# The guard of the last row's second norm moves into ScalarE's square root

## The chip, the cores and the metric

The kernel runs on one core of a Trainium2 chip, as one program. A core has five engines that run their own instruction streams and wait for each other by semaphores: TensorE (PE in the profile; PEld is its weight load), VectorE (DVE), ScalarE (ACT), GpSimd (POOL) and SyncE (SP), the last of which only issues transfers here. The metric is the time of one execution on the device in microseconds, as a median over runs.

## The reference

Eight rows of 750 tokens with 128 channels pass a small tokenizer network, which warps each row to 375 tokens, then a linear attention block and a routed feed-forward layer, both with a residual. What matters here is the end of a row:

```python
def _layernorm(x, axis=-1, eps=1e-05):
    m = jnp.mean(x, axis=axis, keepdims=True)
    v = jnp.var(x, axis=axis, keepdims=True)
    return (x - m) / jnp.sqrt(v + eps)
...
    h = h + _L0_attn_ref(_layernorm(h, axis=-1), ...)
    h = h + _L0_ffn_ref(_layernorm(h, axis=-1), ...)
```

In the feed-forward layer each normalized token goes to the expert with the largest of 16 logits, as long as its place among that expert's tokens, counted over all rows in order, is below a capacity; the expert's output (or the token itself) is weighted by the softmax probability of its choice.

## The kernel before

A row's 375 tokens lie as 3 groups of 125 partitions (GJ = 3, TP = 125) by 128 channels; a statistic of each token is a tile of 125 by 3. The order of every engine's work is written out by hand, call by call, for rows 0 to 7. A call's helper waits for counters of other engines (`after(engine, counter, row, n)`), and its last instruction raises a counter of its own.

The second norm of a row (the one ahead of the feed-forward layer) goes as follows. VectorE's `moments2` takes the statistics of the three groups (L2061) and aggregates them to mean and variance in `mv2` (L2065, three instructions, the last of which raises `c_mv2`), and then adds the guard EPS to the three variances (L2070, into `rs3`, raising `c_var2`). For rows 0 to 6 GpSimd raises the sum to the power -0.5 (L545). For the last row, ScalarE takes its square root (`own_root3`, L727) and VectorE the reciprocal (`own_norm3`, L2078). `normal2` then normalizes (L2098, three instructions), TensorE turns the tokens (L1383), ScalarE copies them to `W1f` (L640), and TensorE computes the logits (L1393), to which VectorE adds a bias (L2105).

Rows 6 and 7, the last two, don't go through the scatter and gather that rows 0 to 5 take. For each expert, VectorE's `own_tokens` (L2208) masks the row's tokens by their choice, and TensorE's `dense` multiplies them by that expert's weights (L1477), adding up in PSUM. `own_tokens` of row 6 are still running when the last row's norm is due, so they stand between its steps: this is VectorE's order there.

```python
            moments2(7, 6)
            own_tokens(6, 8)
            own_norm3(7, 6)
            normal2(7, 6)
            own_tokens(6, 9)
            ...
            own_tokens(6, 14)
            take_logits(7, 6)
            own_tokens(6, 15)
            route(7, 6)
            spread_choice(7)
            own_counts(7, 6)
            own_experts(7)
```

`spread_choice` copies each token's choice over the channels (L2173), `own_counts` copies the running count per expert (L2083) and adds the row's three groups to it (L2087), and `own_experts` compares the turned choice with the experts' numbers (L2201), behind which the 16 `own_tokens` of the last row follow. `finish_row` (L2222) weights the outputs of each row, and SyncE and ScalarE write them out.

In the same microseconds GpSimd fetches the outputs of rows 0 to 5 by indirect DMAs whose descriptors it makes itself (L573, 18 of them, in the order of rows 1, 3, 4, 0, 2, 5). At the start, GpSimd fills the constant tiles, each of which raises `s_const`; who needs them waits for `N_CONST`.

Of the kernel before, what the change touches and what calls it, by code (L numbers as in the profile page):

```python
# [15 lines left out]
ALU = mybir.AluOpType  # L16
ACT = mybir.ActivationFunctionType
# [14 lines left out]
def after(eng, counted, b, k):  # L32

    eng.wait_ge(counted.sem, counted.count(b, k))


def audio_tower(nc, x, x_t, W1, b1, W2, b2, W3, b3, norm_w, w_qkv, mem_kv, w_out, b_out, out_norm_w,
# [24 lines left out]
    EPS = 1e-5  # L62
    ROOT_C = float(C) ** 0.5
    LAST = B - 1
# [5 lines left out]
    with ExitStack() as ctx:  # L70
        def sb(name, shape, dt=F32):
            return ctx.enter_context(nc.sbuf_tensor(name, shape, dt))
# [4 lines left out]
        def sem(name):  # L77
            return ctx.enter_context(nc.semaphore(name))
# [16 lines left out]
        tri_b = sb("tri_b", [TP, TP], BF16)  # L95
        neg_g = sb("neg_g", [TP, G])
        m_half = sb("m_half", [TP, GJ])
        euler = sb("euler", [TP, TJ])
        rank = sb("rank", [TP, E])
        rank_e = sb("rank_e", [TP, 1])  # L100
# [78 lines left out]
        mv2 = sb("mv2", [TP, GJ, 2])  # L179
        rs3 = sb("rs3", [TP, 2, GJ])  # L180
# [51 lines left out]
        s_const = sem("s_const")  # L232
# [239 lines left out]
        def _(pool):  # L472
# [25 lines left out]

            pool.iota(rank_e[:], pattern=[[0, 1]], base=E, channel_multiplier=-1,
                      allow_small_or_imprecise_dtypes=True).then_inc(s_const, 1)  # L500
            pool.memset(m_half[:], -0.5).then_inc(s_const, 1)
            pool.memset(euler[:], float(np.e)).then_inc(s_const, 1)
            pool.memset(sx[:], 0.0).then_inc(s_const, 1)
# [3 lines left out]
            pool.memset(xl[:, 0:1].bitcast(F32), 0.0).then_inc(s_const, 1)  # L507
            pool.wait_ge(s_const, N_CONST)

# [128 lines left out]
        def _(act):  # L638
# [83 lines left out]
                nc.scalar.activation(rs2[:, 1], rs2[:, 0], ACT.Sqrt).then_inc(c_rt2.sem, 1)  # L722

            def own_root3(b, prev):
                after(act, c_var2, b, 1)
                after(act, c_xf, prev, 1)
                nc.scalar.activation(rs3[:, 1], rs3[:, 0], ACT.Sqrt).then_inc(c_rt3.sem, 1)  # L727

            def route_exp(b, prev):

# [430 lines left out]
            take_qt(7, 6, 2)  # L1161
            own_root2(7, 6)
            own_root3(7, 6)
            take_xft(7, 6)
            route_exp(7, 6)
# [7 lines left out]
        def _(pe):  # L1173
# [32 lines left out]
            def layer2_first(j, ks):  # L1206

                _, cols = half_cols(j)
                for k in ks:
                    pe.wait_ge(s_w2l, k + 1)  # L1210
                    if k < 2:
                        pe.wait_ge(s_h1l, 1)
                    else:
                        after(pe, c_h1l, 0, 1)
                    hi, lo = h1h[:, k, 0, cols], h1l[:, k, 0, cols]
                    ps = psB[j][0:TP, :]
                    mm(ps, lo, W2h[:, k, :], start=k == 0, stop=False)
                    mm(ps, hi, W2l[:, k, :], start=False, stop=False)
                    last = mm(ps, hi, W2h[:, k, :], start=False, stop=k == HK - 1)
                if HK - 1 in ks:  # L1220
                    last.then_inc(c_l2.sem, 1)
# [185 lines left out]
            def setup():  # L1407

                pe.wait_ge(s_wr, 16 * N_WR)
                pe.wait_ge(s_const, N_CONST)  # L1410

# [444 lines left out]
        def _(dve):  # L1856
            vec = nc.vector
# [8 lines left out]
            def split_weights():  # L1866
# [4 lines left out]
                vec.tensor_tensor(Wql[:], Wqf, Wqh[:], ALU.subtract).then_inc(s_prep, 1)  # L1871
                dve.wait_ge(s_const, N_CONST)
                dve.wait_ge(s_prep, N_PREP)
# [78 lines left out]
            def moments1(b, prev):  # L1952
# [3 lines left out]
                after(dve, c_bn, b, 3)  # L1956
                dve.wait_ge(s_const, N_CONST)
                for j in range(GJ):
# [99 lines left out]
            def moments2(b, prev):  # L2058
                after(dve, c_h2, b, 1)
                for j in range(GJ):  # L2060
                    vec.bn_stats(st2[:, j, :], h2[:, j, :]).then_inc(c_bn2.sem, 1)  # L2061
                after(dve, c_bn2, b, 3)
                dve.wait_ge(s_const, N_CONST)
                for j in range(GJ):
                    last = vec.bn_aggr(mv2[:, j, :], st2[:, j, :])  # L2065
                last.then_inc(c_mv2.sem, 1)
                after(dve, c_mv2, b, 1)
                if prev is not None:
                    after(dve, c_rs3, prev, 1)
                vec.tensor_scalar(rs3[:, 0], mv2[:, :, 1], EPS, None, ALU.add).then_inc(c_var2.sem, 1)  # L2070

            def own_norm2(b, prev):
                after(dve, c_rt2, 0, 1)
# [233 lines left out]
            bias2(2, 1, 1)  # L2307
            residual(0, None)
            moments2(0, None)
            bias2(2, 1, 2)  # L2310
            normal2(0, None)
# [38 lines left out]
            bias2(3, 2, 1)  # L2350
            residual(1, 0)
            moments2(1, 0)
            bias2(3, 2, 2)
            normal2(1, 0)
# [38 lines left out]
            bias2(4, 3, 1)  # L2393
            residual(2, 1)
            moments2(2, 1)
            bias2(4, 3, 2)
            normal2(2, 1)
# [241 lines left out]

TP = 125  # L2640
TJ = 6
N_CONST = 14
N_WR = 11
N_PREP = 8

# [30 lines left out]
```

## Time and profile before

| what | value |
|---|---|
| time, median of 3 runs | 391.16 us (390.75 to 391.23) |
| profiled execution, time | 391.2 us |
| profiled execution, span from first to last instruction | 389.5 us |
| busy: TensorE, VectorE, ScalarE, GpSimd | 374.1, 333.7, 226.0, 111.9 us |
| granted TensorE clock over the span | 0.995 of full speed |

The span is that of one execution; its time holds 1.7 us more, around the program. Busy times are sums over the whole and overlap each other; what one instruction is worth depends on whether the engine behind it waits.

### The profile page before, as it was taken

Reading aid. Unit: us, or ns where it says so; the run is one execution under the profiler, and the core shown is the slowest. Engines: PE = TensorE matmul, PEld = TensorE weight load, DVE = VectorE, ACT = ScalarE, POOL = GpSimd, SP = SyncE. Lnnn points to the kernel's source line nnn. Section 1 sums busy time; section 2 is a strip of 40 time slices with the busy share of each in tenths; the row PEclk is TensorE's granted clock in tenths of the full one; section 3 lists DMA queues with packets and bytes.
Section 4 is the critical chain, followed back from the end, with each engine's and each line's share of the span. In section 5 each row is a group of like instructions: output and inputs, shape, how many; then the busy total and the mean of one; then the engine's idle time right before and its main releaser. Section 6 shows DMA issues by size and latency. Waiting matters only on the chain.

```text
span 389.5 us, 7890 instructions
## 1 busy us (share of the span) xinstructions
PE 374.1 (96%) x2702; PEld 326.8 (84%) x2702; DVE 333.7 (86%) x916; ACT 226.0 (58%) x432; POOL 111.9 (29%) x136
## 2 busy tenths in 40 slices
PE   8999899999999999999999999999999999999993
PEld 8887788888889888888888888888888889988993
DVE  5687869969897999799998989799998994898996
ACT  5653369627981699249943895279815662684300
POOL 6111301031152216221424033314121520206880
PEclk9999999999999999999999999999999999999997
DMA  7767003002000020002000200100000044151116
GB/s 225 194 206 266 2 1 85 3 0 80 8 20 3 9 80 18 6 0 85 8 16 1 85 3 22 48 0 14 9 2 0 9 114 104 53 153 31 41 44 170
DMA packets 16406, 21.58 MB, mean 55 GB/s; under 512 B 4930, under 2 KB 11928, under 8 KB 15934
## 3 DMA queue, kind: packets, MB, share of 16 engines
q1 hardware_dynamic: 12398, 18.30, 16.0%
q0 software_dynamic: 2880, 2.35, 2.5%
q10 hardware_dynamic: 1088, 0.42, 0.4%
q8 instruction: 22, 0.36, 0.4%
q14 instruction: 18, 0.15, 0.1%
HBM read 14.40 MB, written 6.62 MB: 54 GB/s over the span
## 4 chain that ended last, share of the span: by engine, by line
PE 61%; DVE 16%; ACT 11%; issue 8%; POOL 3%; DVEq 0%; POOLq 0%; ACTq 0%
PE psB L1233 7%; PE psB L1235 7%; PE psB L1234 7%; PE psC L1260 6%; PE psC L1371 4%; PE psC L1178 4%; PE psC L1179 4%; PE psC L1180 4%; DVE A L1941 2%; ACT h2b L670 2%; ACT L670 2%; ACT ek L712 2%; PE psC L1351 2%; PE psC L1483 1%; DVE A L1944 1%
## 5 line engine op out<-in xcount | busy, mean ns | idle before, releaser
L1233 PE MATMUL psB<-W2h,h1l 128*125 128x512 f32 x184 | 74.5, 405 | 0.0
L1234 PE MATMUL psB<-W2l,h1h 128*125 128x512 f32 x184 | 72.5, 394 | 0.0
L1235 PE MATMUL psB<-W2h,h1h 128*125 128x512 f32 x184 | 72.5, 394 | 0.0
L670 ACT ACTIVATE h2b<-h2b 125x512 f32<-125x512 f32 x48 | 29.8, 627 | 31.0 <-DVE h2b L1896 30.8
L1235 PEld LDWEIGHTS psB<-W2h,h1h 128*125 128x125 f32 x184 | 34.1, 185 | 8.5
L1234 PEld LDWEIGHTS psB<-W2l,h1h 128*125 128x125 f32 x184 | 34.2, 186 | 7.0
L1233 PEld LDWEIGHTS psB<-W2h,h1l 128*125 128x125 f32 x184 | 34.1, 185 | 6.9
L1896 DVE TENSOR_TENSOR h2b<-psB,b2r 125x512 f32<-125x512 f32 x48 | 32.7, 685 | 5.1 <-PE psB L1235 5.0
L653 ACT ACTIVATE h<-psA,b1c 128x376 f32<-128x376 f32 x60 | 33.2, 580 | 6.2 <-PE psA L1180 4.7
L1903 DVE CUSTOM_DVE_ANT_0 h2b<-h2b,W3r 125x512 f32<-125x512 f32 x48 | 32.2, 683 | 1.5 <-ACT h2b L670 1.4
L516 POOL TENSOR_TENSOR dx<-xt 125x640 f32<-125x640 f32 x8 | 12.9, 1617 | 63.8 <-PE psC L1260 53.0
L1260 PE MATMUL psC<-dx,A 125*125 125x128 f32 x252 | 29.4, 275 | 0.8 <-DVE A L1944 0.6
L1260 PEld LDWEIGHTS psC<-dx,A 125*125 125x125 f32 x252 | 28.0, 188 | 2.4 <-DVE A L1944 2.4
L563 POOL DMA_INDIRECT slot_x<-xf,idx_s x18 | 27.4, 1520 | 9.2 <-DVE idx_g L2140 4.6
L1885 DVE TENSOR_TENSOR h1l<-h,h1h 128x1504 fp32r<-128x1504 f32 x15 | 26.1, 1739 | 1.9 <-ACT h1h L640 1.8
L556 POOL TENSOR_TENSOR cnt<-cnt,oh 125x16 bf16<-125x16 bf16 x21 | 6.8, 322 | 64.6 <-DVE oh L2127 63.5
L524 POOL TENSOR_TENSOR sg<-euler,sg 125x6 f32<-125x6 f32 x7 | 9.4, 1341 | 54.4 <-DVE sg L1910 54.3
L640 ACT ACTIVATE xh<-psC 128x375 fp32r<-128x375 f32 x7 | 3.4, 483 | 36.3 <-PE psC L1272 36.3
L640 ACT ACTIVATE h1h<-h 128x1504 fp32r<-128x1504 f32 (+1 forms) x17 | 23.9, 1405 | 0.1
L1371 PE MATMUL psC<-m,qT 128*125 128x128 f32 x192 | 22.5, 273 | 1.0 <-ACT qT L640 0.8
L1371 PEld LDWEIGHTS psC<-m,qT 128*125 128x125 f32 x192 | 21.6, 188 | 1.4 <-DVE m L2027 1.4
L1178 PE MATMUL psA<-xTl,W1h 128*128 128x376 f32 x59 | 22.4, 380 | 0.3 <-ACT h L653 0.2
(285 smaller groups left out, 965.2 us busy)
## 6 DMA issues: line engine op xcount, KB each, us to landing
xTf<-in_x_t SPq DMA_DIRECT2D x16, 187.5 KB, 2.5
xt<-in_x SPq DMA_DIRECT2D x8, 336.0 KB
slot_x<-eb_parts SPq DMA_DIRECT2D x2, 960.0 KB, 11.2
basef<-in_L_tok_W SPq DMA_DIRECT2D x4, 256.0 KB, 5.1
ewT<-in_expert_t SPq DMA_DIRECT2D x1, 1024.0 KB, 7.2
ewf<-slot_x SPq DMA_DIRECT2D x2, 480.0 KB, 6.1
h2b<-slot_x SPq DMA_DIRECT2D x2, 480.0 KB, 8.7
slot_y<-h SPq DMA_DIRECT2D x4, 240.0 KB, 2.4
```

Of the source, the lines that this page charges most:

```text
L563: pool.indirect_dma_start(out=slot_x, out_offset=bass.IndirectOffsetOnAxis(ap=idx_s[:, j:j + 1], axis=0), in_=xf[:, j, :], in_offset=None, ...
L640: return nc.scalar.activation(out_, in_, ACT.Copy)
L653: nc.scalar.activation(h1[:, k, i, :], bank_l1(b, n)[:, 0:HP], ACT.Gelu, bias=b1c[:, k:k + 1]).then_inc(c_g1.sem, 1)
L670: nc.scalar.activation(slot, slot, ACT.Gelu).then_inc(c_g2.sem, 1)
L1178: mm(ps, wh, ml, start=True, stop=False)
L1233: mm(ps, lo, W2h[:, k, :], start=k == 0, stop=False)
L1234: mm(ps, hi, W2l[:, k, :], start=False, stop=False)
L1235: last = mm(ps, hi, W2h[:, k, :], start=False, stop=k == HK - 1)
L1260: last = mm(bank_warp(b)[0:TP, g * C:(g + 1) * C], A[:, j, g * TP:(g + 1) * TP], dx[:, j, :], start=j == 0, stop=j == TJ - 1)
L1371: last = mm(psC[0][0:TP, j * C:(j + 1) * C], qT[:, j, p, :], m[:, p, :], start=p == 0, stop=p == PAIRS - 1)
L1896: vec.tensor_tensor(h2b[:, h2_slot(j), :], psB[j % 2][0:TP, :], b2r, ALU.add).then_inc(c_b2.sem, 1)
L1903: vec.tensor_tensor_reduce(h2b[:, h2_slot(j), :], h2b[:, h2_slot(j), :], W3r, 1.0, 0.0, ALU.mult, ALU.add, z[:, j:j + 1]).then_inc(c_z.sem, 1)
```

## The change

For the last row alone, VectorE no longer adds EPS to the variance. ScalarE's square root reads the variances from `mv2` itself and adds EPS as its bias, which it reads from a new tile of one column that GpSimd fills with the other constants. For that it waits for `c_mv2` in place of `c_var2`, and for the constants too. Rows 0 to 6 keep the addition, since GpSimd's power needs it.

```diff
         m_half = sb("m_half", [TP, GJ])
+        eps_c = sb("eps_c", [TP, 1])
         euler = sb("euler", [TP, TJ])
...
             pool.iota(rank_e[:], pattern=[[0, 1]], base=E, channel_multiplier=-1,
                       allow_small_or_imprecise_dtypes=True).then_inc(s_const, 1)
+            pool.memset(eps_c[:], EPS).then_inc(s_const, 1)
             pool.memset(m_half[:], -0.5).then_inc(s_const, 1)
...
             def own_root3(b, prev):
-                after(act, c_var2, b, 1)
+                after(act, c_mv2, b, 1)
                 after(act, c_xf, prev, 1)
-                nc.scalar.activation(rs3[:, 1], rs3[:, 0], ACT.Sqrt).then_inc(c_rt3.sem, 1)
+                act.wait_ge(s_const, N_CONST)
+                nc.scalar.activation(rs3[:, 1], mv2[:, :, 1], ACT.Sqrt, bias=eps_c[:, 0:1]).then_inc(c_rt3.sem, 1)
...
                 last.then_inc(c_mv2.sem, 1)
-                after(dve, c_mv2, b, 1)
-                if prev is not None:
-                    after(dve, c_rs3, prev, 1)
-                vec.tensor_scalar(rs3[:, 0], mv2[:, :, 1], EPS, None, ALU.add).then_inc(c_var2.sem, 1)
+                if not row_is(b, LAST):
+                    after(dve, c_mv2, b, 1)
+                    if prev is not None:
+                        after(dve, c_rs3, prev, 1)
+                    vec.tensor_scalar(rs3[:, 0], mv2[:, :, 1], EPS, None, ALU.add).then_inc(c_var2.sem, 1)
...
-N_CONST = 14
+N_CONST = 15
```

On VectorE, from the last row's aggregation to its normalization, this stood before (`rs` is `rs3`, `mv` is `mv2`, `xt` the first slot of the ring that holds masked tokens of row 6; in brackets the semaphores that a row waits for):

```order
L2065 BN_AGGR mv<-st 125x2 [waits s_const,c_bn2]
L2065 BN_AGGR mv<-st 125x2 x2
L2070 TENSOR_SCALAR rs<-mv 125x3 [waits c_rs3,c_mv2]
L2208 SCALAR_TENSOR_TENSOR xt<-psA,xfT 128x375 [waits s_dense6]
L2078 RECIPROCAL rs<-rs 125x3 [waits c_rt3]
L2098 TENSOR_SCALAR xf<-h,mv,rs 125x128 [waits c_xft,c_base,c_rs3,c_mv2]
L2098 TENSOR_SCALAR xf<-h,mv,rs 125x128 x2
```

and this stands there now, with line numbers that are 3 or 4 higher:

```order
L2068 BN_AGGR mv<-st 125x2 [waits s_const,c_bn2]
L2068 BN_AGGR mv<-st 125x2 x2
L2212 SCALAR_TENSOR_TENSOR xt<-psA,xfT 128x375 [waits s_dense6]
L2082 RECIPROCAL rs<-rs 125x3 [waits c_rt3]
L2102 TENSOR_SCALAR xf<-h,mv,rs 125x128 [waits c_xft,c_base,c_rs3,c_mv2]
L2102 TENSOR_SCALAR xf<-h,mv,rs 125x128 x2
```

One row is gone, and the masking of row 6 follows the aggregation. On ScalarE, from the last copy of the attention to the copy of the turned tokens, this stood before:

```order
L640 ACTIVATE qT<-psC 128x500 [waits c_fin,c_qt]
L722 ACT_TABLE_LOAD [waits c_h2]
L722 ACTIVATE rs<-rs 125x3 [waits c_ro]
L727 ACTIVATE rs<-rs 125x3 [waits c_xf,c_var2]
L640 ACTIVATE W1f<-psC 128x375 [waits c_lg,c_xft]
```

and this stands there now:

```order
L642 ACTIVATE qT<-psC 128x500 [waits c_fin,c_qt]
L724 ACT_TABLE_LOAD [waits c_h2]
L724 ACTIVATE rs<-rs 125x3 [waits c_ro]
L730 ACTIVATE rs<-mv,eps_c 125x3 [waits s_const,c_xf,c_mv2]
L642 ACTIVATE W1f<-psC 128x375 [waits c_lg,c_xft]
```

No row moved; the second root has another input, a bias and other waits, and no table is loaded between the roots.

## Rows read from the trace of the kernel before

**Rows 1.** Chain of waits around the edit: start us, us, engine, tile, line.

```profile
362.30 0.64 DVE rs L2070
...
362.96 0.21 ACT rs L727
...
363.20 0.19 DVE rs L2078
...
363.47 0.33 DVE xf L2098
...
363.99 0.60 DVE xf L2098
...
364.63 0.54 PE psC L1383 x3
...
370.12 0.61 DVE kT L2201
```

**Rows 2.** Timeline of VectorE there: start us, us, engine, line, operation, out<-in, shapes, count.

```profile
362.12 0.15 DVE L2065 BATCH_NORM_AGGREGATE mv<-st 125x2 f32<-125x6 f32 x1
...
362.38 0.55 DVE L2208 SCALAR_TENSOR_TENSOR xt<-psA,xfT 128x375 f32<-128x375 f32 x1
...
364.25 0.54 DVE L2208 SCALAR_TENSOR_TENSOR xt<-psA,xfT 128x375 f32<-128x375 f32 x1
```

**Rows 3.** Three lines of VectorE: ns min/median/max, first and last start us.

```profile
L2045 DVE TENSOR_SCALAR rs<-ss x8: 168/169/230, 85.6 to 359.5; 125x3 f32<-125x3 f32 x8
L2070 DVE TENSOR_SCALAR rs<-mv x8: 168/168/628, 89.2 to 362.3; 125x3 f32<-125x3 f32 x8
L2098 DVE TENSOR_SCALAR xf<-h,mv,rs x24: 337/342/586, 90.4 to 364.0; 125x128 f32<-125x128 f32 x24
```

**Rows 4.** Timeline of GpSimd, three of its gathers.

```profile
361.67 1.29 POOL L573 DMA_INDIRECT A<-slot_y,idx_g  x1 [0.31 <-issue]
363.26 1.29 POOL L573 DMA_INDIRECT A<-slot_y,idx_g  x1 [0.30 <-issue]
...
368.03 1.28 POOL L573 DMA_INDIRECT h<-slot_y,idx_g  x1 [0.30 <-issue]
```

**Rows 5.** Timeline at 45 us, where GpSimd makes differences and VectorE adds a guard.

```profile
45.15 0.47 DVE L1964 TENSOR_SCALAR rs<-mv 125x3 f32<-125x3 f32 x1
...
43.51 2.09 POOL L516 TENSOR_TENSOR dx<-xt 125x640 f32<-125x640 f32 x1 [9.75 <-PE psC L1260]
```

**Rows 6.** Two lines of ScalarE, without a bias and with one read from a tile.

```profile
L727 ACT ACTIVATE rs<-rs x1: 205/205/205, 363.0 to 363.0; 125x3 f32<-125x3 f32 x1
...
L740 ACT ACTIVATE sg<-z,b3n x1: 298/298/298, 314.0 to 314.0; 125x6 f32<-125x6 f32 x1
```

**Rows 7.** Timeline of VectorE from the logits to the count.

```profile
366.52 0.54 DVE L2208 SCALAR_TENSOR_TENSOR b2r<-psA,xfT 128x375 f32<-128x375 f32 x1
367.09 0.21 DVE L2105 TENSOR_TENSOR lg<-psC,swbr 125x48 f32<-125x48 f32 x1
...
369.25 0.16 DVE L2083 COPY cnt<-cnt 125x16 bf16<-125x16 bf16 x1
```

**Rows 8.** Timeline of TensorE around the transposes.

```profile
363.42 0.60 PE L1477 MATMUL psB<-ewT,W3r 128*125 128x128 f32 x4
...
365.01 0.38 PE L1477 MATMUL psA<-ewT,xt 128*125 128x128 f32 x2
...
366.32 0.72 PE L1393 MATMUL psC<-swT,W1f 128*125 128x16 f32 x6
```

**Rows 9.** The last gather, the landings of all 18, and the last outputs.

```profile
379.17 1.29 POOL L573 DMA_INDIRECT A<-slot_y,idx_g  x1 [0.30 <-issue]
...
DMA to landing us min/median/max: 3.2/3.4/4.3
...
383.89 2.44 DVE L2222 SCALAR_TENSOR_TENSOR A<-A,ck,basef 125x128 f32<-125x128 f32 x9
```

**Rows 10.** GpSimd's first work behind the constants.

```profile
17.65 1.58 POOL L516 TENSOR_TENSOR dx<-xt 125x640 f32<-125x640 f32 x1 [10.74 <-DMA xs<-in_x]
```

## The prediction

> **What bounds the kernel now.** I read the page first: the profiled execution has a span of 389.5 us and a time of 391.2, as the table above has them, so 1.7 us lie around the span; the three runs have a median of 391.16, and the sum below is made against 391.2. TensorE is the busiest engine over the whole, but the change touches 8 us near the end, so the share of busy time says nothing here and I went to the chain of waits [rows 1]. There the edited step stands on the chain itself: VectorE's addition of the guard (L2070) at 362.30, ScalarE's root (L727) at 362.96, VectorE's reciprocal (L2078) at 363.20, the three normalizations (L2098) from 363.47 on, TensorE's transposes (L1383) at 364.63, then TensorE without a gap until the comparison L2201 at 370.12, and VectorE from there to the end. Whatever the edit saves is therefore saved at the end, unless another engine is late next.
>
> The second thing to see is that the addition is on the chain with 0.64 us, though it handles 3 columns. Its line's eight instructions have 168 ns at the median and 628 at most [rows 3]; the last row's is the 628. The same is seen on two more TENSOR_SCALAR lines of these microseconds: L2045 has 230 for 168, and the third L2098 has 586 for 342 [rows 1, 3]. What goes with it is GpSimd, which issues the gathers of the last phase: one indirect DMA starts every 1.59 us and lasts 1.29 [rows 4]. L2070 ended 628 ns after 362.30, at 362.93, and the gather that began at 361.67 ended at 362.96; the third L2098 ended at 363.99 + 0.59 = 364.58, the next gather at 363.26 + 1.29 = 364.55. Away from the gathers the same stretching stands once more: at 45.15 a TENSOR_SCALAR of 3 columns took 0.47 and ended at 45.62, while GpSimd's subtraction ended at 43.51 + 2.09 = 45.60 [rows 5]. So a VectorE TENSOR_SCALAR between SBUF tiles can be held until GpSimd's instruction is over. The instruction queued behind it isn't held: L2208 started at 362.38 and took its usual 0.55 [rows 2].
>
> **What the change removes and what then sets the time.** VectorE loses one instruction, with its 0.64 us of the chain, 0.46 of which is the hold (628 less 168 ns).
>
> ScalarE's root now waits for the moments. The third aggregation ends at 362.12 + 0.15 = 362.27 [rows 2]; the addition followed it by 0.03 and the root followed the addition by 0.03, so the root can start at 362.30. Its two other waits, for the constants and for the row before, were met long ago, and behind it on ScalarE stands only the copy of the turned tokens, which waits for TensorE. Its duration is not in the trace in this form. The bounds are 205 ns, the root of now, and 298, the one exponential with a bias read from a tile, over 6 columns [rows 6]. I take 298, the nearest in form, and get an end at 362.60 and a reciprocal that may start at 362.63.
>
> VectorE meanwhile goes straight from the aggregation to L2208, which stands ahead of the reciprocal. L2208 started 0.08 after the addition [rows 1, 2]; behind the third aggregation that gives 362.12 + 0.08 = 362.20. Back to back, these instructions start 0.45 apart: six from 364.25 to 366.52, five steps [rows 2, 7]. So the reciprocal starts at 362.65. The longer root is hidden by L2208; without that cover it would be 0.09 longer than now. The reciprocal moves from 363.20 to 362.65, by **0.55 us**.
>
> The three normalizations follow as they do now, from 363.47 - 0.55 = 362.92; the third starts at 363.44. The next gather starts at 363.26, so the third is 0.18 into it. In the present trace the first and second started 0.21 and 0.47 into that same gather (363.47 and 363.73, the three being 0.26 apart) and show no stretching: only the third, 0.73 into it, has more than the median. At 0.18 I expect no hold: 0.34 us, an end at 363.78 in place of 364.58, 0.80 earlier.
>
> TensorE can take the transposes 0.05 later, at 363.83, but has the products of the other row ahead of them, which end at 363.42 + 0.60 = 364.02 [rows 8]. Matmuls overlap by 0.16 there (the products behind the transposes started 0.16 before these ended), so 363.86: 0.77 earlier than 364.63. TensorE is gapless behind it; the logits (L1393) end at 367.04 - 0.77 = 366.27 [rows 8].
>
> Here VectorE is late next. Its six L2208 come only 0.55 earlier, the last starting at 365.97, so the addition to the logits (L2105) can start at 366.42, in place of 367.09 [rows 7]: **0.67 us**. Now it waits for TensorE; after the change for VectorE itself. From there to L2201 everything on VectorE is a chain of short instructions that moves by 0.67, and TensorE's part before L2201, moved by 0.77, has slack. L2201 starts at 369.45. Behind it VectorE runs on to the last output as now. The last gather does not bind: it starts at 379.17 and gathers land 3.2 to 4.3 us after their start, so by 383.5 [rows 9]; the rows that need it start at 383.89 + 6 x 0.263 = 385.47, and then at 384.80.
>
> On GpSimd one memset of a column joins those at the start. It hides under 10.74 us of idle time there [rows 10] and costs nothing; it would cost its own length only if that idle time went.
>
> The sum is 391.2 - 0.67 = **390.5 us**. The gain would be 0.10 less if L2208 started only where the addition does now (362.30), and 0.02 less if the root took 0.04 more than I took; a root of 205 ns would change nothing.
>
> **The rivals.**
>
> *The hold comes back at the count's copy.* After the logits VectorE copies 16 columns of the running count (L2083), between SBUF tiles, now at 369.25, when the gather of 368.03 is all but over. Moved by 0.67 it starts at 368.58, 0.55 into that gather [rows 4, 7]. The trace holds an instruction that started 0.63 into one (L2070) and does not hold one that started at 0.47, so 0.55 lies just between. If it is held, it ends with the gather at 368.03 + 1.28 - 0.03 = 369.28, not at 368.74, and L2201, three dependent additions behind, moves from 370.12 by only 0.13: **391.1 us**. Against it: the second normalization also takes two scalars from tiles, so its data may have come later than 0.47, and it still passed; and no row tells whether a copy is held at all. The width of this term is 0 to 0.54.
>
> *The third normalization is held after all.* The Trainium skill says (SBUF — State Buffer, "Who interferes with whom") that VectorE's copies and tensor_scalars in their two-port modes and GpSimd share one port pair, locked for a whole instruction by the one that starts first. By that rule the third normalization, started 0.18 after the gather, waits for its end. It would end at 364.58 as now, TensorE and the logits would not move, and VectorE's 0.55 would be lost at L2105: **391.2 us**, no change. The rule's block at the end agrees with the three stretched instructions; its lock from the start does not, since two normalizations started inside a gather and passed at the usual duration.
>
> *The gather of the last row comes late, and the kernel is slower.* The outputs are written 0.67 earlier, so they share the DMA engines longer with the last gathers. The place is the last three L2222 behind 385.47. It decides once the last gather lands after 384.80, and gives a time above that of before when it lands after 385.47, that is 6.3 us after its start, where the longest of 18 took 4.3 [rows 9]; to be slower by 0.2% it needs 7.1, giving **392.0 us**. Nothing in the profile speaks for it.
>
> *The profiled execution was an unlucky one.* One of the three runs took 390.75, 0.45 less than the profiled one, about the hold at L2070. Where GpSimd's phase spares that instruction, the reciprocal would start at 362.38 + 0.45 = 362.83, and the change is worth about 0.2 to 0.4: around **390.6** against a before of 390.8.
>
> **How the numbers follow.** Chances: the forecast 0.52, the copy held 0.27, the third normalization held 0.12, a luckier before 0.06, the late gather 0.03. The bound to tell a change from none is 0.2%, 0.78 us, below 390.38. The forecast lies 0.15 above that, and single runs scatter over 0.48 us, so I give 0.2 of its 0.52 to faster, 0.03 more to the others together. Slower gets the late gather's 0.03 and 0.02 for scatter; the rest, 0.72, is within. The forecast's own range is 390.3 to 390.8 by that scatter; reaching up over the held copy and to the held normalization, the range is 390.3 to 391.2.
>
> **What the profile after would show.** The root at about 362.30 with nearly 300 ns; the reciprocal at 362.65, behind L2208 and not behind the root; three normalizations without a stretch; the transposes right behind the products; no idle time before the addition to the logits; the copy of the count with 0.16 us, or with 0.7 us if the first rival holds; the comparison at 369.45. All this is told in phases to the gathers: where GpSimd starts them 0.1 us earlier or later than in this execution, the copy or the first normalization falls on the other side, and the prediction is wrong by up to half a microsecond.

## The result and the profile after

The changed kernel takes **390.14 us** (median of 17 runs, 389.79 to 390.68) against 390.9 of the kernel before (17 runs beside it, 390.68 to 392.0): a ratio over all runs of 0.9975 with a 95% interval of 0.9969 to 0.9982 (the two medians alone give 0.9981), about a fifth to a quarter of a per cent faster. The forecast was 390.5, within 390.3 to 391.2, so the measured time lies 0.16 us below the range. The profiled execution took 390.38 with a span of 388.7 us, where that of before took 391.2 with 389.5.

The chain of waits of the changed kernel, at the place of [rows 1] (start us, us, engine, tile, line; lines are 3 to 4 higher than before):

```profile
362.00 0.31 DVE mv L2068 x3
362.31 0.43 DVE xt L2212
362.75 0.12 DVE rs L2082
...
362.94 0.88 DVE xf L2102 x3
...
366.55 0.11 DVE lg L2109
...
368.66 0.09 DVE cnt L2087
...
369.45 0.61 DVE kT L2205
```

The addition and the root are gone from the chain. Between the aggregation and the reciprocal stands the masking of row 6 (L2212), and from there to the comparison L2205 the chain never leaves VectorE, where before it ran over ScalarE and TensorE. The timelines of the same stretch, VectorE's, then ScalarE's, then TensorE's, then GpSimd's (start us, us, engine, line, operation, out<-in, shapes, count):

```profile
362.23 0.52 DVE L2212 SCALAR_TENSOR_TENSOR xt<-psA,xfT 128x375 f32<-128x375 f32 x1
362.68 0.17 DVE L2082 RECIPROCAL rs<-rs 125x3 f32<-125x3 f32 x1
362.94 0.88 DVE L2102 TENSOR_SCALAR xf<-h,mv,rs 125x128 f32<-125x128 f32 x3
...
366.47 0.19 DVE L2109 TENSOR_TENSOR lg<-psC,swbr 125x48 f32<-125x48 f32 x1
...
367.39 0.20 DVE L2122 TENSOR_TENSOR le<-lg,mx 125x48 f32<-125x48 f32 x1
367.51 0.21 DVE L2124 TENSOR_TENSOR eq<-eq,rank 125x48 f32<-125x48 f32 x1
...
368.58 0.16 DVE L2087 COPY cnt<-cnt 125x16 bf16<-125x16 bf16 x1
...
376.65 0.62 DVE L2147 TENSOR_SCALAR keep<-pos 125x3 f32<-125x3 f32 x1
...
383.22 2.44 DVE L2226 SCALAR_TENSOR_TENSOR A<-A,ck,basef 125x128 f32<-125x128 f32 x9
...
362.35 0.30 ACT L730 ACTIVATE rs<-mv,eps_c 125x3 f32<-125x3 f32 x1 [2.31 <-DVE mv L2068]
...
363.91 0.51 PE L1386 MATMUL psC<-ident,xf 125*128 125x125 f32 x3
...
361.72 1.29 POOL L575 DMA_INDIRECT A<-slot_y,idx_g  x1 [0.30 <-issue]
363.31 1.29 POOL L575 DMA_INDIRECT A<-slot_y,idx_g  x1 [0.30 <-issue]
...
368.07 1.29 POOL L575 DMA_INDIRECT h<-slot_y,idx_g  x1 [0.30 <-issue]
```

This execution is 0.05 late at the aggregation, so 0.05 comes off each time to compare it. The root takes 0.30 in place of 0.21; the reciprocal starts at 362.63 (363.20 in [rows 1]); the three normalizations take 0.88 together, with no stretch (their line's longest of 24 is 357 ns, where [rows 3] have 586); the transposes start at 363.86; the addition to the logits at 366.42, where [rows 7] have 367.09; the comparison at 369.40, where [rows 1] have 370.12. So 0.67 us are gained at the logits and 0.72 at the comparison. The last outputs start at 383.22 where [rows 9] have 383.89, which with the 0.05 off is 0.72 earlier too. The 0.05 between the logits and the comparison come from two instructions that the kernel before shows so (its timeline of VectorE):

```profile
368.02 0.25 DVE L2118 TENSOR_TENSOR le<-lg,mx 125x48 f32<-125x48 f32 x1
368.19 0.20 DVE L2120 TENSOR_TENSOR eq<-eq,rank 125x48 f32<-125x48 f32 x1
```

The subtraction L2118 took 251 ns there, with a gather beginning 0.01 behind its start (368.03 in [rows 4]), and the product behind it came 0.17 later; in the changed kernel it takes 0.20 inside a gather, and the product comes 0.12 later. What the span gains beyond the chain lies behind the last output of VectorE: from its end (383.22 + 2.44 = 385.66) to the end of the span it took 0.15 less than before (386.33 to 389.5).

One hold is seen: `keep` (L2147) took 0.62 for 3 columns, 0.63 into the gather of 376.02. Its first reader (L2160) starts at 378.87, and the masking behind it went on meanwhile; it costs nothing.

### The profile page after: what moved, and what is told of

Same layout as the page of the kernel before. It is cut to its first block, busy times and chain, and to the rows that moved or that the text cites. A ratio compares the mean times of both kernels' runs of the same rounds, so it can differ in the third digit from the quotient of the medians.

```text
span 388.7 us, 7889 instructions
## 1 busy us (share of the span) xinstructions
PE 373.8 (96%) x2702; PEld 326.4 (84%) x2702; DVE 333.9 (86%) x915; ACT 226.1 (58%) x432; POOL 111.2 (29%) x137
## 4 chain that ended last, share of the span: by engine, by line
PE 70%; DVE 14%; issue 7%; ACT 5%; POOL 3%; DVEq 0%; POOLq 0%; ACTq 0%
PE psB L1236 9%; PE psB L1238 9%; PE psB L1237 9%; PE psC L1263 6%; PE psC L1181 4%; PE psC L1182 4%; PE psC L1183 4%; PE psC L1374 4%; PE psC L1354 2%; PE psC L1339 2%; PE psC L1329 2%; PE psA L1181 2%; PE psC L1486 1%; PE psA L1183 1%; PE psA L1182 1%
## 5 line engine op out<-in xcount | busy, mean ns | idle before, releaser
L1888 DVE TENSOR_TENSOR h1l<-h,h1h 128x1504 fp32r<-128x1504 f32 x15 | 27.0, 1803 | 1.4 <-ACT h1h L642 1.2
```

The costliest lines, as they stand in the source:

```text
L1888: vec.tensor_tensor(h1l[:, :, i, :], h1[:, :, i, :], h1h[:, :, i, :], ALU.subtract).then_inc(c_h1l.sem, 1)
```

## The experiments

The theory of the prediction: a VectorE instruction of certain kinds (TENSOR_SCALAR, perhaps copies) between SBUF tiles that starts late in one of GpSimd's gathers is held to the gather's end; the change pays because it takes one such hold off the chain and moves the next candidates to places where they pass. The rival: the addition of before was long because of what stands behind it on VectorE (L2208 ended 0.001 us after it), and GpSimd is a coincidence. Ratios below are to the kernel before on the same chip, with 95% intervals.

**The change again.** The changed kernel itself, in two more series.

> The changed kernel once more, beside the kernel before on the same chip. The theory of the hold (a TENSOR_SCALAR of VectorE is held to the end of GpSimd's gather) gives 0.67 us less at the comparison L2201 and at the start of the last output, whatever the absolute times are; the rest of the difference of the medians would be scatter of the last output's landing. If the change is worth more than that in itself, the difference stays at 0.75 to 1.0 us and the profile shows a second place where it arises.

> The changed kernel a third time, on one chip with the next run. From its two medians, 390.1 to 390.3. The sum of its steps against the kernel before stays 0.67 us; a larger difference of the medians is put down to nothing that the profile shows.

Measured: 390.23 against 390.97, ratio 0.9981 (0.9972 to 0.9990), and 390.34 against 391.09, 0.9980 (0.9971 to 0.9989). With the first series the medians differ by 0.76, 0.74 and 0.75 us. The steps in both profiles stand as in the first one to within 0.03 us behind the aggregation, with 7.45, 7.47 and 7.44 us from the aggregation to the comparison (8.17 in the kernel before). So the chain itself gains 0.70 to 0.73, a little more than the 0.67 of the sum; the 0.05 from the logits to the comparison are there in all three.

**The guard in another form.** The kernel before, with a tile of guards for the last row:

```diff
-                vec.tensor_scalar(rs3[:, 0], mv2[:, :, 1], EPS, None, ALU.add).then_inc(c_var2.sem, 1)
+                if row_is(b, LAST):
+                    vec.tensor_tensor(rs3[:, 0], mv2[:, :, 1], eps_t[:], ALU.add).then_inc(c_var2.sem, 1)
+                else:
+                    vec.tensor_scalar(rs3[:, 0], mv2[:, :, 1], EPS, None, ALU.add).then_inc(c_var2.sem, 1)
```

> The kernel before, with the last row's guard still added by VectorE, but as a TENSOR_TENSOR with a tile of guards. Theory of the hold: a TENSOR_TENSOR is not held, so L2070 takes 0.17 in place of 0.63, the reciprocal starts at 362.83 behind L2208 (0.37 earlier), the third normalization falls out of its hold too, and the comparison L2201 comes 0.49 us earlier: about 390.4 against 390.9. Rival: the addition's end was late because L2208, directly behind it, was running (both ended at 362.93); then the TENSOR_TENSOR takes 0.63 as well and nothing changes, 390.9.

Measured: 390.82, ratio 0.9996 (0.9987 to 1.0005), no change. VectorE's timeline shows why:

```profile
362.35 0.16 DVE L2073 TENSOR_TENSOR rs<-mv,eps_t 125x3 f32<-125x3 f32 x1
362.43 0.54 DVE L2213 SCALAR_TENSOR_TENSOR xt<-psA,xfT 128x375 f32<-128x375 f32 x1
362.89 0.16 DVE L2083 RECIPROCAL rs<-rs 125x3 f32<-125x3 f32 x1
...
368.76 0.63 DVE L2088 COPY cnt<-cnt 125x16 bf16<-125x16 bf16 x1
...
370.17 0.61 DVE L2206 TENSOR_SCALAR kT<-psC,rank_e 125x375 f32<-125x375 f32 x1
```

The same addition at the same place, with the same instruction behind it, takes 0.16 in place of 0.63: the rival falls, the theory's first half stands. But the gain is given back at the copy of the count. It now starts 0.62 into the gather that began at 368.13 and takes 0.63 in place of 0.16, and the comparison is where it was. The prediction's first rival, the hold at the copy, exists; here its price is all that was gained: 8.16 us from the aggregation to the comparison, 8.17 before.

**The addition kept as a dead instruction.** The changed kernel, with the last row's addition back on VectorE, for nobody:

```diff
-                if not row_is(b, LAST):
-                    after(dve, c_mv2, b, 1)
-                    if prev is not None:
-                        after(dve, c_rs3, prev, 1)
-                    vec.tensor_scalar(rs3[:, 0], mv2[:, :, 1], EPS, None, ALU.add).then_inc(c_var2.sem, 1)
+                after(dve, c_mv2, b, 1)
+                if prev is not None:
+                    after(dve, c_rs3, prev, 1)
+                vec.tensor_scalar(rs3[:, 0], mv2[:, :, 1], EPS, None, ALU.add).then_inc(c_var2.sem, 1)
```

> The changed kernel, with the last row's addition put back on VectorE as a dead instruction: the root still reads the variances and adds the guard itself. Theory of the hold: the addition is held to the end of the gather as before, 0.6 us, but nobody waits for it; L2208 starts at 362.38, the reciprocal at 362.83, and the comparison L2201 comes 0.49 us earlier than before, 0.18 later than in the changed kernel: about 390.4. Rival: a held instruction holds what follows on VectorE; then the reciprocal waits for the hold's end at 362.93 or later and most of the gain is gone, 390.6 to 390.9.

Measured: 390.76, ratio 0.9997 (0.9988 to 1.0006).

```profile
361.85 0.65 DVE L2073 TENSOR_SCALAR rs<-mv 125x3 f32<-125x3 f32 x1
361.93 0.57 DVE L2211 SCALAR_TENSOR_TENSOR xt<-psA,xfT 128x375 f32<-128x375 f32 x1
362.38 0.17 DVE L2081 RECIPROCAL rs<-rs 125x3 f32<-125x3 f32 x1
...
368.26 0.63 DVE L2086 COPY cnt<-cnt 125x16 bf16<-125x16 bf16 x1
```

The dead addition is held for 0.65, and the reciprocal starts 0.53 after it all the same: a hold nobody waits for costs its place in the order, 0.08. These 0.08, with the 0.12 by which the addition starts later behind the moments than the masking does in the changed kernel, are enough to bring the copy 0.63 into its gather (367.63), where it is held. The expectation missed this: it took 0.49 through to the end. The time alone would fit the rival (390.6 to 390.9); the reciprocal's start does not.

**The copy moved later.** The changed kernel, with one idle instruction ahead of the copy:

```diff
+            vec.tensor_tensor(idle[:], ones[0:TP, :], ident[0:TP, :], ALU.add)
             own_counts(7, 6)
```

> The changed kernel, with one addition of 125x128 (an idle tile, read by nobody) ahead of the copy of the running count, which moves the copy from 0.51 to about 0.77 us into the gather that begins at 368.07. If copies are held like a TENSOR_SCALAR, the copy ends with the gather at 369.33, 0.5 to 0.6 us long, and the comparison L2201 comes 0.5 to 0.6 us later than in the changed kernel: about 390.7. If copies are not held, the copy takes its 0.16 us and the comparison comes 0.26 later, by the addition alone: about 390.4.

Measured: 390.82, ratio 0.9996 (0.9987 to 1.0005); the copy started at 368.83, 0.70 into the gather of 368.13, and took 0.56, to 0.03 before the gather's end. An instruction of 0.2 us between two steps costs 0.6.

**Guard and copy both in the other form.** As the guard's run, and the copy of the count as the larger of itself and itself:

```diff
-                vec.tensor_copy(cnt[:, 0, :], cnt[:, GJ, :]).then_inc(c_cnt.sem, 1)
+                vec.tensor_tensor(cnt[:, 0, :], cnt[:, GJ, :], cnt[:, GJ, :], ALU.max).then_inc(c_cnt.sem, 1)
```

> The kernel before, with the last row's guard and the copy of the running count both as TENSOR_TENSOR (the count as the larger of itself and itself). In the run with the guard alone, the 0.49 us were gained at the addition to the logits and lost again at the copy, held for 633 ns. Theory of the hold: a TENSOR_TENSOR copy takes its 0.17 at 0.62 us into the gather too, the comparison stays 0.49 us earlier than before, and the time is about 390.4 to 390.5. Rival: something else makes VectorE wait there for the gather's end (the additions to the count, or the copy in any form); then the count still takes until 369.4 and the time is that of before, 390.9.

Measured: 390.31, ratio 0.9978 (0.9969 to 0.9987).

```profile
362.50 0.16 DVE L2073 TENSOR_TENSOR rs<-mv,eps_t 125x3 f32<-125x3 f32 x1
...
368.91 0.15 DVE L2088 TENSOR_TENSOR cnt<-cnt 125x16 bf16<-125x16 bf16 x1
...
369.78 0.61 DVE L2206 TENSOR_SCALAR kT<-psC,rank_e 125x375 f32<-125x375 f32 x1
```

The copy stands 0.62 into its gather (368.29) as in the guard's run and takes 0.15. With the form of two instructions changed and no work removed, 0.54 of the change's 0.72 us are there at the comparison (7.63 us behind the aggregation, for 8.17). The medians differ by more, 0.91; the interval reaches down to 0.51, and the profile shows no second place for the rest.

**The gathers moved.** The kernel before, with a fill of 192 idle columns on GpSimd behind the first gather, and then one of 512 (the edit shown; the first fills `idle[:, 0:192]`):

```diff
             fetch(1, 0, 1)
+            pool.memset(idle[:], 0.0)
             fetch(1, 1, 3)
```

> The kernel before, with a fill of 192 idle columns on GpSimd behind the first gather, so that all later gathers start 0.2 to 0.3 us later and nothing on VectorE is changed. Theory of the hold: the guard's addition (L2070) starts 0.35 to 0.45 us into a gather in place of 0.63, is not held and takes 0.17; the copy of the count comes 0.49 earlier and 0.35 to 0.55 into its gather and is not held, or just at the bound; about 390.4, without any change to the edited step. If the fill delays the gathers by another amount, the addition is held where it starts later than 0.6 into a gather and is free elsewhere. Rival: the length of the addition comes from VectorE's own order; then it takes 0.63 wherever the gathers are, 390.9.

> The kernel before, with a fill of 512 idle columns on GpSimd behind the first gather. The fill of 192 columns ended 0.19 before the next gather and moved it by 0.03 only; this one should last some 0.6 us and move all later gathers by 0.3 to 0.4, with nothing changed on VectorE. Theory of the hold: the guard's addition then starts 0.25 to 0.35 us into a gather and takes 0.17; the reciprocal comes 0.37 earlier; the first normalization starts about 1.05 into the gather and is held for 0.1 to 0.2 instead; the third is free. At the addition to the logits 0.2 to 0.4 are left, and the copy of the count comes about 0.5 into its gather, at the bound, free or held: 390.7, or 391.1 where it is held. Rival: the length of the addition comes from VectorE's own order, L2208 behind it; then it takes 0.63 here too, and the time is that of before.

Measured: 391.24, ratio 1.0005 (0.9996 to 1.0014), and 391.62, ratio 1.0013 (1.0004 to 1.0022). Something else happened than either theory said. With the first fill (VectorE's rows, then GpSimd's):

```profile
359.44 0.41 DVE L2047 TENSOR_SCALAR rs<-ss 125x3 f32<-125x3 f32 x1
...
362.37 0.65 DVE L2072 TENSOR_SCALAR rs<-mv 125x3 f32<-125x3 f32 x1
...
358.60 1.28 POOL L574 DMA_INDIRECT A<-slot_y,idx_g  x1 [0.31 <-issue]
...
361.77 1.28 POOL L574 DMA_INDIRECT A<-slot_y,idx_g  x1 [0.30 <-issue]
```

and with the second:

```profile
359.46 0.66 DVE L2047 TENSOR_SCALAR rs<-ss 125x3 f32<-125x3 f32 x1
...
362.64 0.65 DVE L2072 TENSOR_SCALAR rs<-mv 125x3 f32<-125x3 f32 x1
...
358.85 1.30 POOL L574 DMA_INDIRECT A<-slot_y,idx_g  x1 [0.30 <-issue]
...
362.04 1.28 POOL L574 DMA_INDIRECT A<-slot_y,idx_g  x1 [0.30 <-issue]
```

The gather around the first norm's guard (L2045 before) began at 358.49 in the kernel before, at 358.60 with the first fill and at 358.85 with the second. That is 0.11 and 0.36 later; the 0.03 that the second expectation gives for the first fill is not what the trace has. The guard stood 1.03 into this gather before, then 0.84, then 0.61, and was held for 0.06 (230 for 169 in [rows 3]), then 0.24, then 0.49. All that follows on VectorE came later with it, and the second norm's guard met its gather at 0.60 both times and was held again (0.65). The hold moves with GpSimd alone, VectorE's order being the same, which is what the theory says and what VectorE's own order does not explain. It also ties VectorE's steps to the gathers' beat, which the prediction had not seen, so these runs never brought the second guard to a place where it would be free.

**Every form changed, and the copy earlier.** The changed kernel, with the first norm's guard and the copy as TENSOR_TENSOR for the last row, and the copy ahead of the comparison of the logits:

```diff
-                vec.tensor_scalar(rs2[:, 0], ss[:], 1e-24, None, ALU.max).then_inc(c_ro.sem, 1)
+                if row_is(b, LAST):
+                    vec.tensor_tensor(rs2[:, 0], ss[:], tiny[:], ALU.max).then_inc(c_ro.sem, 1)
+                else:
+                    vec.tensor_scalar(rs2[:, 0], ss[:], 1e-24, None, ALU.max).then_inc(c_ro.sem, 1)
...
-                vec.tensor_copy(cnt[:, 0, :], cnt[:, GJ, :]).then_inc(c_cnt.sem, 1)
...
                 vec.tensor_reduce(mx[:], lg[:], AX.X, ALU.max).then_inc(c_mx.sem, 1)
+                if row_is(b, LAST):
...
+                    vec.tensor_tensor(cnt[:, 0, :], cnt[:, GJ, :], cnt[:, GJ, :], ALU.max).then_inc(c_cnt.sem, 1)
```

> The changed kernel, with three further edits for the last row: the first norm's guard as a TENSOR_TENSOR (it is held for 66 ns now), the copy of the count as a TENSOR_TENSOR, and this copy ahead of the comparison of the logits, where VectorE waits anyway. Theory of the hold: 0.07 from the first norm; from the copy, 0.26 off the chain in front of the additions to the count, of which 0.08 reach the comparison, since TensorE's turned choices are ready only 0.04 before 369.37. About 0.15 less than the changed kernel, 390.0, and no hold left on the chain. If TensorE were already the bound there, 0.07 alone.

> The changed kernel with the first norm's guard and the count's copy as TENSOR_TENSOR and the copy moved ahead, once more. In its first profile the comparison came 0.08 earlier behind the aggregation than in the changed kernel, and the first norm was not held, worth 0.07: 0.15 below the changed kernel on the same chip, 390.0 to 390.1. If these two pieces were lost behind the comparison, no difference.

Measured: 390.0 against 391.22, ratio 0.9973 (0.9963 to 0.9984), and 390.02 against 391.09, 0.9976 (0.9966 to 0.9986), on the chip where the changed kernel had 390.34. It beats the kernel before clearly; its intervals overlap those of the changed kernel, so that it beats that one too is not shown by the times. From its second profile:

```profile
359.26 0.16 DVE L2051 TENSOR_TENSOR rs<-ss,tiny 125x3 f32<-125x3 f32 x1
...
366.87 0.15 DVE L2121 TENSOR_TENSOR cnt<-cnt 125x16 bf16<-125x16 bf16 x1
...
369.08 0.61 DVE L2211 TENSOR_SCALAR kT<-psC,rank_e 125x375 f32<-125x375 f32 x1 [0.23 <-PE psC L1461]
```

The first guard is not held, the copy hides, and the comparison now waits 0.23 for TensorE: the bound has passed to the turned choices, as expected. From the aggregation to the comparison it takes 7.37 us, where the changed kernel takes 7.44 to 7.47.

## Why the prediction was right and wrong

**The steps stand up to the logits.** The chain, the root at 0.30, the masking as its cover, the reciprocal 0.55 earlier (0.57 measured), the third normalization out of its hold, the transposes behind the products, VectorE late next at the logits: with the 0.05 by which the execution is late, each lies within 0.02 us of its forecast up to the logits, which came 0.67 earlier as forecast. Only behind them was 0.05 more gained.

**The rivals.** The copy was not held: it started 0.505 us into its gather in the changed kernel, 0.49 and 0.36 in its two other profiles. The forecast had it at 0.55; the 0.05 of L2118 brought it forward. At 0.62, 0.63 and 0.70, in three of the runs above, the copy is held and takes the gain with it. So the chance of 0.27 was for a real mechanism, a tenth of a microsecond away, and that the forecast came through is in part luck: no run shows what happens to a copy at 0.55. The third normalization started 0.18 into a gather and was not held, so the rival of a lock from the gather's start falls. No output waited for a late gather. The rival of an unlucky profiled execution was right that 391.2 was high and wrong about why: with the gathers moved by 0.11 and by 0.36 the guard was held all the same. The three profiles of the changed kernel show where runs of one kernel differ: the aggregation, ahead of the edited place, starts at 362.00, 361.77 and 361.55 (times 390.38, 390.23 and 390.06). What makes it differ is open.

**The closing sentence of the prediction** holds that gathers 0.1 us earlier or later would change the outcome by half a microsecond. Between the three profiles of the changed kernel the gathers start up to 0.4 us apart (361.72, 361.50, 361.30), but VectorE moves with them, and the steps are the same.

**The step that failed is the base of the sum.** The time of 390.5 is 391.2 - 0.67, with 391.2 from the one profiled execution of before, and the lower end of the range, 390.3, hangs on the same number. But 391.2 was a high one: the 17 runs beside the result have a median of 390.9, and from that the same sum gives 390.23, below the range. In the other four series (33, 24, 15 and 19 runs) the median of the kernel before is 390.97, 391.22, 391.09 and 391.09, and single runs reach from 390.58 to 392.25. The three runs shown had scattered over 0.48 us, which the text used for the forecast's own range and not for its base; from the lowest of them, 390.75, the sum gives 390.08. Of the 0.39 by which 390.53 lies above the measured 390.14, 0.30 belong to the base and 0.09 to the gain. The miss is of the size of the scatter between series: in the third one the changed kernel itself took 390.34, which lies inside the range.

**A smaller part is the size of the gain.** The medians differ by 0.74 to 0.76 in three series, where the sum had 0.67. The term that was short is the stretch from the logits to the comparison, in which everything was to move by 0.67: it moved by 0.72, since the subtraction (L2118) no longer takes 251 ns across a gather's beginning. The remaining 0.02 to 0.04 are within the scatter. In the pair of profiles 0.15 more came from the last transfer's end. Over the profiles of these kernels that stretch took 2.9 to 3.2 us without regard to what was changed, so it is scatter as far as they show.

**The chance of faster.** Against each series' own kernel before, the gain stands at the bound of 0.2% (ratios of 0.9975, 0.9981 and 0.9980), so the runs do not say whether 0.23 was too low. The sum lay 0.11 us short of that bound, so that a small gain elsewhere was enough to reach it.

## What to carry to other kernels

A small VectorE instruction that takes three times its usual length is to be looked up by start and end against the other engines' rows. Where it waits for another engine, as here, the length is not a cost of its own: it can vanish by changing its form, and come back at the next instruction of that kind when the order moves by a tenth of a microsecond. So what an edit saves there is only known when the later candidates' places in the other engine's beat are worked out too; better to take all of them out of that kind. And where the effect is a fraction of a per cent, the base of the forecast needs more than the one profiled execution.

## What the runs showed of the hardware

- A TENSOR_SCALAR of 3 columns and a COPY of 16 between SBUF tiles end about 0.03 us before the end of GpSimd's indirect DMA when they start 0.60 or more into its 1.29 us (0.60, 0.61, 0.62, 0.63, 0.63 and 0.70, all held, in the runs shown). The copy was free at 0.36, 0.49 and 0.505, a TENSOR_SCALAR of 128 columns at 0.18 and 0.47, and one of 3 columns as late as 0.54 (second profile of the kernel with every form changed, VectorE's row and GpSimd's):

```profile
376.28 0.17 DVE L2153 TENSOR_SCALAR keep<-pos 125x3 f32<-125x3 f32 x1
...
375.74 1.28 POOL L577 DMA_INDIRECT A<-slot_y,idx_g  x1 [0.30 <-issue]
```

- TENSOR_TENSOR of the same data at 0.62 was not held, nor RECIPROCAL or the masking anywhere, nor the copy of a broadcast column, which took 0.54 at each of its places. The Trainium skill (SBUF — State Buffer, "Who interferes with whom") has tensor_scalars and copies in their two-port modes share a port pair with GpSimd and takes `tensor_tensor` out against the making of descriptors, the reason being marked there as inferred. The runs agree on who is held and until when, but not that the lock lasts the whole instruction: the starts from 0.18 to 0.54 passed at their usual length.
- A TENSOR_TENSOR between SBUF tiles that began 0.01 to 0.03 ahead of a gather took 0.05 to 0.06 longer: L2118 had 251 ns in the kernel before, and 254 and 259 with the gathers moved, for 200; an addition to the count had 224 to 226 for 167 in the three runs with a held copy. No run varies this alone.
- A held instruction does not stop the one behind it: with the dead addition, the masking L2211 ran beside a hold with 0.57 in place of 0.52, and the reciprocal started 0.45 behind it as in the changed kernel.
- A hold sets the phase of what follows: with gathers every 1.59 us, the end of the first norm's guard, held, put the second one 0.60 to 0.63 into a gather in the kernel before and in both kernels with moved gathers.
- ScalarE's bias read from a tile cost 93 ns (297 for 205) with 3 columns.
